# Retention layer with routed FFN on 8 cores: order and queues of the first loads, order of the first products, first projection in pieces

## The chip, the cores and the metric

The kernel runs on the 8 cores of one Trainium2 chip, one sequence of 4096 rows on each; the cores share no data. A core has TensorE (PE, matrix products into PSUM), VectorE (DVE), ScalarE (ACT), GpSimd (POOL), SyncE (SP, which only issues transfers here), and 16 DMA engines that serve the queues of SP, ACT and POOL. The metric is the device time in microseconds (us) of the slowest of the 8 cores; lower is better.

## The reference

For each sequence x (4096 x 1024): z = layernorm(x); q, k, v, g = z @ W (6144 columns in all, 1024 + 1024 + 2048 + 2048); q and k are rotated by tables of position; retention in 8 heads with a decay per head; a norm over each head's 256 values; then

```python
ret = out.transpose(0, 2, 1, 3).reshape(b, t, V_DIM)
normed = ((g - mu) * jax.lax.rsqrt(var + GN_EPS)).reshape(b, t, V_DIM)
gate = jax.nn.silu(hidden_states @ W_g)
proj_out = gate * normed @ W_proj
x = x + proj_out
```

After it comes an FFN: layernorm, the mean over the sequence chooses one of 8 experts, whose small down and up products (64 wide) are added to x. The change does not touch this second part.

## The kernel before

A core works through 32 tiles of 128 rows. All weights stay in SBUF as bf16: `w_sb` in 12 blocks nb = 0 to 11 of 512 columns (0, 1 are q; 2, 3 are k; 4 to 7 are v; 8 to 11 are the gate) and `wp_sb` (Wproj) in four quarters j. They are read as f32 from DRAM (2 MB a block) and cast by the transfer (1 MB a block written), which POOL's queue does. For a tile t: DVE takes the statistics of x (`ln1_bn`, `ln1_aggr`), POOL a power of the variance (`ln1`, L409 and L413), DVE writes z (`ln1_apply`, L899), PE transposes it (`tz`, L565; from tile 5 on a DMA does), ACT copies it to zT (`ev_zT`, L1277). `block_qkvg(t, nb)`, written (t, nb) here, is 8 products of 128x128 by 128x512 into one of three banks PA (L535); ACT takes each bank out (`ev_block`). `tq` and `tk` transpose the rotated q and k, `scores` forms kT by qT (L604), DVE multiplies by the decay mask (`masked`), `outputs` forms the result of two heads (L617, and L620 with the state U), `state` the update of U (L631, then DVE at L1012). DVE norms and gates it (`gn_stats`, `gn_aggr`, POOL's `gn` at L417 and L421, `gn_apply` L962, `gating` L969), `tg` transposes it to ggT (copied by ACT, L1302), and `block_proj(t, h)` is 16 products with `wp_sb` (L555); `x_add(t, h)` adds its bank to x (L977) and frees it.

Every engine runs its own list, written out by hand, and engines wait for one another on semaphores. The banks PA are taken in the order of `a_order()`, those of the transposes in the order of `t_order()`: a block waits until the one three places ahead of it is out of its bank. Steady state is tiles 4 to 30: in iteration i, PE does blocks 0 to 3 of tile i with the outputs of i-1 between, both projections of i-2, and blocks 4 to 11 with the states of i-1 and the scores of i.

The front is different. While weights still arrive, tiles 0, 1 and 2 go through each block together: (0,nb), (1,nb), (2,nb), with transposes, scores, outputs and states of these tiles put in at fixed places, and blocks 0 to 3 of tile 3 after the blocks named in `FRONT_QK` (L26): (3,0) and (3,1) after nb = 2, (3,2) after nb = 3, (3,3) after nb = 7. Then come blocks 4 to 10 of tile 3, tk(3), both projections of tile 0, (3,11) and the projections of tile 1. In this front `wp_sb` and other tiles lend their space: zT, q, k, v and the gate of tile 0 and the tables of tile 0 (tab0) lie in `wp_sb`, the tables of tile 1 (tab1) in zacc. So the quarters of Wproj are loaded late: quarter 3 waits for the gating of tile 0, and quarter 2, the last, for its transposes (L484 to L492).

The loads of the front: SP loads x0. ACT loads the identity, the constants `cst` and the triangle `tri`. POOL issues x1, x2, w0, w1, tab0, then does ln1(0), then x3, w2, tab1, w3, ln1(1), the tables of tile 2 (tabq, tabk), w4, w5, ln1(2) and so on (L435 to L463). From w6 on, a block's load waits until the one six places ahead has landed (L394 to L397):

```python
def load_w(nb):
    if nb >= 6:
        E.wait_ge(S[f"w_in{nb - 6}"], 16)
    E.dma_start(out=w_sb[:, nb], in_=d_w[:, nb]).then_inc(S[f"w_in{nb}"], 16)
```

Of the kernel before, what the change touches and what calls it, by code (L numbers as in the profile page):

```python
# [25 lines left out]
FRONT_QK = {2: (0, 1), 3: (2,), 7: (3,)}  # L26


def a_order():
# [5 lines left out]
    for i in range(3, NT + 2):  # L35
# [4 lines left out]
        if i < NT:  # L40
            order += [(nb, i) for nb in range(4, NB - 1)]
        if i == 3:
            order += [("p0", 0), ("p1", 0)]
        if i < NT:
            order += [(NB - 1, i)]
        if i == 3:
            order += [("p0", 1), ("p1", 1)]
# [8 lines left out]
def t_order():  # L56

    order = [("z", 0), ("z", 1), ("z", 2), ("q", 0), ("z", 3), ("k", 0), ("q", 1), ("k", 1), ("k", 2), ("q", 2),
# [25 lines left out]
def build_nc():  # L84
# [138 lines left out]
    names = ["cst", "id", "ld", "pows", "cset", "mask", "bnr", "cab",  # L223
# [76 lines left out]
    with contextlib.ExitStack() as stack:  # L300
# [5 lines left out]
        def _(E):  # L306
            E.dma_start(out=x_sb[0][:], in_=d_x[0]).then_inc(S["x_in0"], 16)

            def store_xp(t):
                E.wait_ge(S["xadd"], 2 * t + 2)  # L310
                E.dma_start(out=d_xp[t], in_=x_sb[t % 4][:]).then_inc(S[f"xp_out{t % 4}"], 16)
# [33 lines left out]

            E.wait_ge(S["kr"], 2)
# [46 lines left out]
        def _(E):  # L393
# [5 lines left out]
            def load_first_x(t):  # L399
                E.dma_start(out=x_sb[t][:], in_=d_x[t]).then_inc(S[f"xw{t}_in"], 16)  # L400

# [32 lines left out]

            load_first_x(1)  # L435
            load_first_x(2)
            load_w(0)
            load_w(1)
            E.dma_start(out=tab0, in_=d_tabs[0].rearrange("p q n -> p (q n)")).then_inc(S["tab0_in"], 16)
            E.wait_ge(S["cset"], 1)  # L440
            ln1(0)
            load_first_x(3)
            load_w(2)
            E.dma_start(out=tab1, in_=d_tabs[1].rearrange("p q n -> p (q n)")).then_inc(S["tab1_in"], 16)
            load_w(3)
            ln1(1)
            E.dma_start(out=tabq[:], in_=d_tabs[2, :, 0]).then_inc(S["tab2_in"], 16)
            E.dma_start(out=tabk[:], in_=d_tabs[2, :, 1]).then_inc(S["tab2_in"], 16)
            load_w(4)
            load_w(5)  # L450
            ln1(2)
            E.wait_ge(S["cst"], 32)
# [5 lines left out]
            E.wait_ge(S["cset"], 3)  # L458
            load_w(6)
            load_w(7)  # L460
            ln1(3)
# [61 lines left out]
        def _(E):  # L523
# [15 lines left out]
            def block_proj(t, h):  # L539
# [5 lines left out]
                if t == 0 and h == 0:  # L545
                    for j in range(4):
                        E.wait_ge(S[f"wp_in{j}"], 16)
# [9 lines left out]
                mm.then_inc(S["a_mm"], 1)  # L557

# [76 lines left out]

            E.wait_ge(S["id"], 16)
            tz(0)
            tz(1)
            for nb in range(NB):
# [950 lines left out]
```

## Time and profile before

| | |
|---|---|
| median of 3 runs | 1103.05 us (1101.35 to 1104.09) |
| profiled execution, span of the slowest core (core 6) | 1100.8 us |
| spans of the 8 cores | 1093.2 to 1100.8 us |
| PE busy | 1060.4 us, 96% |
| DVE, ACT, POOL busy | 67%, 37%, 16% |
| chain that ended last | PE 92%, DMA 4%, DVE 2% |

A busy PE is not PE at its peak, as products are pipelined. A product of 512 columns starts every 0.216 us at full clock (16 in 3.45 us) and counts as 0.379 us of its own. The median of the runs is 2.25 us above the span of the profiled execution.

### The profile page before, as it was taken

Reading aid. Unit: us, or ns where it says so; the run is one execution under the profiler, and the core shown is the slowest. Engines: PE = TensorE matmul, PEld = TensorE weight load, DVE = VectorE, ACT = ScalarE, POOL = GpSimd, SP = SyncE. Lnnn points to the kernel's source line nnn. Section 1 sums busy time; section 2 is a strip of 40 time slices with the busy share of each in tenths; the row PEclk is TensorE's granted clock in tenths of the full one; section 3 lists DMA queues with packets and bytes.
Section 4 is the critical chain, followed back from the end, with each engine's and each line's share of the span. In section 5 each row is a group of like instructions: output and inputs, shape, how many; then the busy total and the mean of one; then the engine's idle time right before and its main releaser. Section 6 shows DMA issues by size and latency. Waiting matters only on the chain.

```text
span 1100.8 us, 20054 instructions; the slowest of 8 cores (1093.2 to 1100.8 us)
## 1 busy us (share of the span) xinstructions
PE 1060.4 (96%) x5957; PEld 545.4 (50%) x5957; DVE 737.9 (67%) x1834; ACT 403.8 (37%) x736; POOL 177.1 (16%) x267
## 2 busy tenths in 40 slices
PE   3899998999999999999999999999999999999995
PEld 1355544544445545554444544554445455455773
DVE  3336666667677666666777766666677776667686
ACT  2364423333333333333333333333333333336772
POOL 5001011111111111011111111101111111111140
PEclk9999999999999999999999999999999999999897
DMA  9999532344443333434544333333444443229578
GB/s 193 188 185 169 94 105 77 87 107 106 106 106 89 89 79 84 102 89 106 106 106 104 81 95 81 84 94 98 107 106 106 100 84 96 68 68 324 203 305 308
DMA packets 171815, 134.35 MB, mean 122 GB/s; under 512 B 146110, under 2 KB 146238, under 8 KB 169664
## 3 DMA queue, kind: packets, MB, share of 16 engines
q1 hardware_dynamic: 167904, 112.49, 38.9%
q0 software_dynamic: 3376, 20.46, 10.4%
q8 instruction: 52, 0.85, 0.3%
q14 instruction: 51, 0.42, 0.2%
q10 hardware_dynamic: 432, 0.14, 0.1%
HBM read 82.98 MB, written 31.46 MB: 104 GB/s over the span
## 4 chain that ended last, share of the span: by engine, by line
PE 92%; DMA 4%; DVE 2%; issue 1%; POOL 1%; ACT 0%; DVEq 0%; POOLq 0%; ACTq 0%
PE PA L535 58%; PE PA L555 19%; PE PO L617 2%; PE PO L631 2%; PE PO L620 2%; DMA w_sb<-wqkvg 2%; PE PS L604 1%; DMA wp_sb<-wproj 1%; PE PT L591 1%; PE PA L828 1%; PE PT L565 1%; PE PA L850 1%; PE PO L850 1%; PE PS L828 1%; PE PO L780 0%
## 5 line engine op out<-in xcount | busy, mean ns | idle before, releaser
L535 PE MATMUL PA<-w_sb,zT 128*128 128x512 bf16 x2880 | 671.0, 379 | 4.6 <-ACT zT L1277 2.7
L535 PEld LDWEIGHTS PA<-w_sb,zT 128*128 128x128 bf16 x2880 | 278.4, 98 | 285.5 <-issue 5.4
L555 PE MATMUL PA<-wp_sb,aog 128*128 128x512 bf16 x992 | 221.0, 381 | 2.4 <-DMA wp_sb<-wproj 2.4
L1317 ACT ACTIVATE v_sb<-PA,dneg 128x256 bf16<-128x256 f32 x124 | 58.9, 475 | 329.4 <-PE PA L535 329.4
L1019 DVE TENSOR_TENSOR sT<-PS,mask 128x512 bf16<-128x512 f32 x64 | 44.2, 691 | 165.4 <-PE PS L604 165.3
L555 PEld LDWEIGHTS PA<-wp_sb,aog 128*128 128x128 bf16 x992 | 97.4, 98 | 114.2 <-issue 4.9
L1324 ACT ACTIVATE gate<-PA 128x512 bf16<-128x512 f32 x124 | 74.0, 597 | 141.5 <-PE PA L535 141.4
L947 DVE BATCH_NORM_STATS2 gst<-aog 128x6 f32<-128x256 bf16 x120 | 50.9, 425 | 79.6 <-ACT aog L1335 79.6
L1012 DVE SCALAR_TENSOR_TENSOR U<-U,dc,PO 128x256 bf16<-128x256 bf16 x240 | 99.4, 474 | 2.0 <-PE PO L631 1.7
L1335 ACT ACTIVATE aog<-PO 128x512 bf16<-128x512 f32 x120 | 70.9, 593 | 0.6 <-PE PO L620 0.6
L962 DVE TENSOR_SCALAR aog<-aog,gmv,grs 128x256 bf16<-128x256 bf16 x240 | 64.1, 340 | 2.4 <-POOL grs L421 2.4
L421 POOL TENSOR_TENSOR grs<-gve,nhalf 128x8 f32<-128x8 f32 x32 | 62.2, 1943 | 6.5 <-POOL gve L417 6.3
L409 POOL TENSOR_SCALAR r1t<-mv 128x1 f32<-128x1 f32 x32 | 7.2, 225 | 344.1 <-DVE mv L887 344.1
L617 PE MATMUL PO<-v_sb,sT 128*128 128x256 bf16 x248 | 60.8, 273 | 0.8 <-DVE U L1012 0.8
L620 PE MATMUL PO<-U,qT 128*128 128x256 bf16 x248 | 60.8, 273 | 0.0
L1312 ACT ACTIVATE qn<-PA 128x512 bf16<-128x512 f32 x58 | 34.6, 597 | 69.8 <-PE PA L535 69.8
L1319 ACT ACTIVATE v_sb<-PA,dneg 128x256 bf16<-128x256 f32 x124 | 58.0, 468 | 0.0
L417 POOL TENSOR_TENSOR gve<-gmv,e 128x8 f32<-128x8 f32 x32 | 15.0, 467 | 264.8 <-DVE gmv L955 264.8
L1312 ACT ACTIVATE kn<-PA 128x512 bf16<-128x512 f32 x58 | 34.6, 597 | 62.2 <-PE PA L535 62.2
L535 PE MATMUL PA<-w_sb,wp_sb 128*128 128x512 bf16 x192 | 47.5, 398 | 6.0 <-DMA w_sb<-wqkvg 6.0
L977 DVE TENSOR_TENSOR x<-PA,x 128x512 f32<-128x512 f32 x64 | 43.7, 683 | 9.1 <-PE PA L555 9.1
L948 DVE BATCH_NORM_STATS2 gst<-aog 128x6 f32<-128x256 bf16 x120 | 49.1, 409 | 0.0
(262 smaller groups left out, 987.1 us busy)
## 6 DMA issues: line engine op xcount, KB each, us to landing
x<-x SPq DMA_DIRECT2D x29, 512.0 KB, 3.9
xp<-x SPq DMA_DIRECT2D x28, 512.0 KB, 2.7
w_sb<-wqkvg POOLq DMA_DIRECT2D x12, 1024.0 KB, 40.4
w_sb<-xp SPq DMA_DIRECT2D x24, 512.0 KB, 12.4
out<-w_sb SPq DMA_DIRECT2D x24, 512.0 KB, 4.4
tabq<-tabs SPq DMA_DIRECT2D x29, 256.0 KB, 3.0
tabk<-tabs SPq DMA_DIRECT2D x29, 256.0 KB, 3.3
wp_sb<-wproj POOLq DMA_DIRECT2D x4, 1024.0 KB, 16.7
```

The source lines that it names most:

```text
L421: E.tensor_tensor(grs[:], gve[:], nhalf[:], ALU.pow).then_inc(S["grs"], 1)
L535: mm = E.matmul(PA[n % 3][:], zT_of(t)[:, k * 128:(k + 1) * 128], w_sb[:, nb, k, :], start=(k == 0), stop=(k == KF - 1))
L555: mm = E.matmul(PA[n % 3][:], g, wp_sb[:, vt, h * 512:(h + 1) * 512], start=(vt == 0), stop=(vt == 15))
L617: mm = E.matmul(PO[p % 2][:, hh * 256:(hh + 1) * 256], sT[:, h * 128:(h + 1) * 128], v_of(t)[:, h * 256:(h + 1) * 256], start=True, stop=( ...
L620: mm = E.matmul(PO[p % 2][:, hh * 256:(hh + 1) * 256], qT[:, h * 128:(h + 1) * 128], U[:, h * 256:(h + 1) * 256], start=False, stop=True)
L962: last = E.tensor_scalar(o, o, gmv[:, h, 0:1], grs[:, h:h + 1], ALU.subtract, ALU.mult)
L1012: last = E.scalar_tensor_tensor(u, u, dc[:, h:h + 1], kv, ALU.mult, ALU.add)
L1312: E.activation(full[:, (nb % 2) * 512:(nb % 2 + 1) * 512], PA[n % 3][:], AF.Copy).then_inc(S["a_ev"], 1)
L1317: E.activation(v_of(t)[:, h * 256:(h + 1) * 256], PA[n % 3][:, 0:256], AF.Copy, scale=dneg[:, h:h + 1])
L1319: E.activation(v_of(t)[:, (h + 1) * 256:(h + 2) * 256], PA[n % 3][:, 256:512], AF.Copy, scale=dneg[:, h + 1:h + 2]).then_inc(S["a_ev"], 1)
L1324: E.activation(gate_of(t)[:, (nb - 8) * 512:(nb - 7) * 512], PA[n % 3][:], AF.Silu).then_inc(S["a_ev"], 1)
L1335: E.activation(ao_of(t)[:, p * 512:(p + 1) * 512], PO[p % 2][:], AF.Copy).then_inc(S["ao"], 1)
```

## The change

- SP's queue takes over the small loads: x1 and x2 at once behind x0, x3 when w0 has landed, tab0 when w1 has, tab1 when w2 has, the tables of tile 2 when w3 has. POOL's queue issues w0, w1, w2 first, then w3 after ln1(0), w4 after ln1(1), w5 after ln1(2); ln1(3) now stands ahead of w6.
- `tri` gets a semaphore of its own. DVE does ln1_apply(0) ahead of the statistics of x1, and the statistics and z of tile 3 after the mask and ahead of small work on constants.
- PE multiplies the identity by itself, 34, 20 and 8 times ahead of tz(0), tz(1) and (0,0), into a bank that nobody reads.
- tz(2) goes ahead of (1,0), tz(3) after (2,1), and `FRONT_QK` becomes (3,0), (3,1) after nb = 1, (3,2) after nb = 2.
- (3,11) and scores(3,0) go ahead of the projections of tile 0. These are made in pieces by `first_proj`: the products with quarters 0, 1 and 3 of both halves, six products that nobody reads, then those with quarter 2.
- In DVE's iteration 4, x_add(2,0) goes ahead of the statistics of tile 5 and x_add(2,1) behind them, instead of before and after gn_apply; in iteration 3, masked(3,0) goes ahead of x_add(0,0) and x_add(0,1).

The diff, cut to its core:

```diff
-FRONT_QK = {2: (0, 1), 3: (2,), 7: (3,)}
+FRONT_QK = {1: (0, 1), 2: (2,), 7: (3,)}
...
-            order += [(nb, i) for nb in range(4, NB - 1)]
+            order += [(nb, i) for nb in range(4, NB)]
         if i == 3:
-            order += [("p0", 0), ("p1", 0)]
-        if i < NT:
-            order += [(NB - 1, i)]
-        if i == 3:
-            order += [("p0", 1), ("p1", 1)]
+            order += [("p0", 0), ("p1", 0), ("p0", 1), ("p1", 1)]
     return order
...
+            load_first_x(1)
+            load_first_x(2)
+            E.wait_ge(S["w_in0"], 16)
+            load_first_x(3)
+            E.wait_ge(S["w_in1"], 16)
+            E.dma_start(out=tab0, in_=d_tabs[0].rearrange("p q n -> p (q n)")).then_inc(S["tab0_in"], 16)
+            E.wait_ge(S["w_in2"], 16)
+            E.dma_start(out=tab1, in_=d_tabs[1].rearrange("p q n -> p (q n)")).then_inc(S["tab1_in"], 16)
+            E.wait_ge(S["w_in3"], 16)
+            E.dma_start(out=tabq[:], in_=d_tabs[2, :, 0]).then_inc(S["tab2_in"], 16)
+            E.dma_start(out=tabk[:], in_=d_tabs[2, :, 1]).then_inc(S["tab2_in"], 16)
...
-            load_first_x(1)
-            load_first_x(2)
-            load_w(0)
-            load_w(1)
-            E.dma_start(out=tab0, in_=d_tabs[0].rearrange("p q n -> p (q n)")).then_inc(S["tab0_in"], 16)
+            for nb in range(3):
+                load_w(nb)
             E.wait_ge(S["cset"], 1)
             ln1(0)
-            load_first_x(3)
-            load_w(2)
-            E.dma_start(out=tab1, in_=d_tabs[1].rearrange("p q n -> p (q n)")).then_inc(S["tab1_in"], 16)
             load_w(3)
             ln1(1)
-            E.dma_start(out=tabq[:], in_=d_tabs[2, :, 0]).then_inc(S["tab2_in"], 16)
-            E.dma_start(out=tabk[:], in_=d_tabs[2, :, 1]).then_inc(S["tab2_in"], 16)
             load_w(4)
+            ln1(2)
             load_w(5)
-            ln1(2)
-            E.wait_ge(S["cst"], 32)
+            E.wait_ge(S["cst"], 16)
             E.tensor_scalar(ct[:], cst[:, C_BNV:C_BNV + 8], EPS, None, ALU.add).then_inc(S["cset"], 1)
             E.wait_ge(S["cset"], 2)
             E.tensor_tensor(cA[:], ct[:], nhalf[:], ALU.pow).then_inc(S["bnr"], 1)
             E.wait_ge(S["pows"], 4)
             E.tensor_scalar(e2[:], e2[:], EPS, None, ALU.mult).then_inc(S["cset"], 1)
             E.wait_ge(S["cset"], 3)
+            ln1(3)
             load_w(6)
             load_w(7)
-            ln1(3)
             for nb in range(8, NB):
...
-                if t == 0 and h == 0:
-                    for j in range(4):
-                        E.wait_ge(S[f"wp_in{j}"], 16)
...
+            def first_proj():
+
+                n = A_SEQ[("p0", 0)]
+                for sem, val in ggT_done(0):
+                    E.wait_ge(S[sem], val)
+                for piece, rows in enumerate(((0, 1, 3), (2,))):
+                    if piece == 1:
+                        E.wait_ge(S["a_ev"], EV[(11, 3)])
+                        for _ in range(6):
+                            E.matmul(PA[(n + 2) % 3][:], ident[:], w_sb[:, 0, 0, :], start=True, stop=True)
+                    for j in rows:
+                        E.wait_ge(S[f"wp_in{j}"], 16)
+                    for h in range(2):
+                        if piece == 0:
+                            sem, val = a_free(n + h)
+                            E.wait_ge(S[sem], val)
+                        for vt in [4 * j + r for j in rows for r in range(4)]:
+                            mm = E.matmul(PA[(n + h) % 3][:], ggT[:, vt * 128:(vt + 1) * 128],
+                                          wp_sb[:, vt, h * 512:(h + 1) * 512], start=(vt == 0), stop=(vt == 11))
+                        if piece == 1:
+                            mm.then_inc(S["a_mm"], 1)
...
+            def keep_warm(n):
+
+                for _ in range(n):
+                    E.matmul(PO[0][:, 0:128], ident[:], ident[:], start=True, stop=True)
+
             E.wait_ge(S["id"], 16)
+            keep_warm(34)
             tz(0)
+            keep_warm(20)
             tz(1)
+            keep_warm(8)
...
+                elif nb == 0:
+                    tz(2)
                 block_qkvg(1, nb)
-                if nb == 0:
-                    tz(2)
-                elif nb == 2:
...
-                if nb == 2:
+                if nb == 1:
...
-            block_proj(0, 0)
-            block_proj(0, 1)
+            block_qkvg(3, 11)
+            scores(3, 0)
+            first_proj()
             tg(1, 0)
             tg(1, 1)
-            scores(3, 0)
-            block_qkvg(3, 11)
...
+            ln1_apply(0)
             ln1_bn(1)
-            ln1_apply(0)
...
+            ln1_stats(3)
+            ln1_apply(3)
...
+                    x_add(2, 0)
                     ln1_stats(5)
+                    x_add(2, 1)
...
-                if i >= 4:
+                if i > 4:
                     x_add(i - 2, 0)
...
-                    x_add(i - 2, 1)
+                    if i > 4:
+                        x_add(i - 2, 1)
...
+                        masked(i, 0)
                         x_add(0, 0)
                         x_add(0, 1)
-                    if i < NT - 1:
+                    elif i < NT - 1:
...
+            ev_block(3, 11)
             ev_g(1, 0)
             ev_g(1, 1)
-            ev_block(3, 11)
```

## Rows read from the trace of the kernel before

**Rows 1.** Cores: span, mean granted clock; the slowest and one other.

```profile
core 0: 1096.5 us, clock 0.990
...
core 6: 1100.8 us, clock 0.988
```

**Rows 2.** Stretch: length, engines' busy us, PEclk, DMA share, GB/s; core 6, steady state.

```profile
180.00:200.00 20.00, 20.00 (x105) 10.03 (x103) 16.27 (x46) 6.09 (x13) 4.39 (x6) 1.00 0.36 93
```

**Rows 3.** What PE waited for, 0 to 200 us: total us, times, longest.

```profile
PE PT L565 <- DVE z_sb L899: 12.3, 2, 10.7
PE PA L535 <- DMA w_sb<-wqkvg: 6.0, 2, 3.2
PE PA L535 <- ACT zT L1277: 2.7, 2, 1.4
PE PA L555 <- DMA wp_sb<-wproj: 2.4, 1, 2.4
```

**Rows 4.** Chain that ended last, around the first projections: start us, us, what.

```profile
112.05 13.09 DMA wp_sb<-wproj
...
125.56 8.75 PE PA L555 x32
...
137.38 6.91 PE PA L555 x32
```

**Rows 5.** Stretches again: core 6 after its wait for Wproj.

```profile
126.40:129.60 3.20, 3.20 (x9) 1.13 (x8) 0.35 (x1) 0.00 (x0) 0.00 (x0) 0.50 0.00 0
```

**Rows 6.** Stretches: core 1 after its wait for w2.

```profile
34.20:37.40 3.20, 3.20 (x18) 1.51 (x17) 0.00 (x0) 0.60 (x1) 0.50 (x1) 1.00 0.99 175
```

**Rows 7.** Stretches: core 7 after its wait for w2.

```profile
34.20:37.40 3.20, 3.20 (x9) 1.14 (x8) 0.00 (x0) 0.24 (x1) 0.50 (x1) 0.50 1.03 180
```

**Rows 8.** Stretches: core 6, the first transfers.

```profile
2.00:5.00 3.00, 0.00 (x0) 0.00 (x0) 0.13 (x1) 0.00 (x0) 2.54 (x5) 1.00 0.83 249
```

**Rows 9.** DMA queues, 0 to 4.2 us: packets, MB, share; x0's issue and landing.

```profile
q1 hardware_dynamic: 137, 0.52, 35.7%
...
x<-x SPq DMA_DIRECT2D x1, 512.0 KB, 3.7
```

**Rows 10.** DMA queues, 58 to 62 us (SP's q1, POOL's q0); x4's landing.

```profile
q0 software_dynamic: 73, 0.48, 70.5%
q1 hardware_dynamic: 64, 0.26, 20.6%
...
zacc<-x SPq DMA_DIRECT2D x1, 512.0 KB, 14.2
```

**Rows 11.** Timeline: start us, us, operation, [idle before]; z of tile 3, block (0,4).

```profile
26.81 0.69 DVE L879 BATCH_NORM_STATS2 bst<-x 128x6 f32<-128x512 f32 x1 [7.79 <-DMA x<-x]
...
29.88 0.81 DVE L899 TENSOR_SCALAR z_sb<-x,mv,r 128x1024 bf16<-128x1024 f32 x1 [1.34 <-POOL r L413]
...
53.82 3.62 PE L535 MATMUL PA<-w_sb,wp_sb 128*128 128x512 bf16 x16
```

**Rows 12.** Timeline and issues by line: w10's issue and landing.

```profile
49.43 0.53 POOL L397 DMA_DIRECT2D w_sb<-wqkvg  x1 [7.03 <-DMA w_sb<-wqkvg]
...
DMA to landing us min/median/max: 40.7/40.7/40.7
```

**Rows 13.** Chain that ended last: the start of (0,10).

```profile
92.21 1.73 PE PA L535 x8
```

**Rows 14.** Timeline: the copies of ggT of tile 1.

```profile
134.92 1.94 ACT L1302 ACTIVATE aog<-PT 128x1024 bf16<-128x1024 bf16 x2 [10.58 <-PE PT L565]
```

**Rows 15.** Timeline: iteration 4, from the projections of tile 2.

```profile
153.68 6.64 PE L555 MATMUL PA<-wp_sb,aog 128*128 128x512 bf16 x30
...
161.53 2.12 POOL L421 TENSOR_TENSOR grs<-gve,nhalf 128x8 f32<-128x8 f32 x1 [0.20 <-POOL gve L417]
...
166.65 1.89 PE L535 MATMUL PA<-w_sb,zT 128*128 128x512 bf16 x8 [1.65 <-DVE x L977]
...
169.92 0.38 PE L631 MATMUL PO<-v_sb,kr 128*128 128x256 bf16 x2 [1.39 <-DVE U L1012]
```

More of the change, by code:

```diff
@@ L56, in t_order @@
 def t_order():
-    order = [("z", 0), ("z", 1), ("z", 2), ("q", 0), ("z", 3), ("k", 0), ("q", 1), ("k", 1), ("k", 2), ("q", 2),
+    order = [("z", 0), ("z", 1), ("z", 2), ("z", 3), ("q", 0), ("k", 0), ("q", 1), ("k", 1), ("k", 2), ("q", 2),
              ("g0", 0), ("g1", 0), ("z", 4), ("q", 3), ("k", 3), ("g0", 1), ("g1", 1),
@@ L221, in build_nc @@
     PH = [PA[2], PS]
-    names = ["cst", "id", "ld", "pows", "cset", "mask", "bnr", "cab",
+    names = ["cst", "tri", "id", "ld", "pows", "cset", "mask", "bnr", "cab",
              "bst", "mv1", "r1t", "r1", "z", "rot1q", "qr", "rot1k", "kr",
@@ L307, in _, with load_first_x @@
             E.dma_start(out=x_sb[0][:], in_=d_x[0]).then_inc(S["x_in0"], 16)
+            def load_first_x(t):
+                E.dma_start(out=x_sb[t][:], in_=d_x[t]).then_inc(S[f"xw{t}_in"], 16)
             def store_xp(t):
@@ L397, in load_w @@
                 E.dma_start(out=w_sb[:, nb], in_=d_w[:, nb]).then_inc(S[f"w_in{nb}"], 16)
-            def load_first_x(t):
-                E.dma_start(out=x_sb[t][:], in_=d_x[t]).then_inc(S[f"xw{t}_in"], 16)
             def load_wp(j):
@@ L653, in _ @@
                     state(1, 1)
+                elif nb == 0:
+                    tz(2)
                 block_qkvg(1, nb)
-                if nb == 0:
-                    tz(2)
-                elif nb == 2:
+                if nb == 2:
                     tq(0)
@@ L1030, in _ @@
             ln1_apply(2)
-            E.wait_ge(S["cst"], 32)
+            E.wait_ge(S["cst"], 16)
+            E.wait_ge(S["tri"], 16)
             E.wait_ge(S["pows"], 4)
@@ L1144, in iteration @@
                     z_sum(1)
-            ln1_stats(3)
-            ln1_apply(3)
             rotq(0)
@@ L1338, in _ @@
             E.dma_start(out=cst[:], in_=d_cst).then_inc(S["cst"], 16)
-            E.dma_start(out=tri, in_=d_tri).then_inc(S["cst"], 16)
-            E.wait_ge(S["cst"], 32)
+            E.dma_start(out=tri, in_=d_tri).then_inc(S["tri"], 16)
+            E.wait_ge(S["cst"], 16)
             E.activation(ld, cst[:, C_DEC:C_DEC + 8], AF.Ln).then_inc(S["ld"], 1)
@@ L1357, in _ @@
                     ev_o(1, 2)
+                elif nb == 0:
+                    ev_zT(2)
                 ev_block(1, nb)
-                if nb == 0:
-                    ev_zT(2)
-                elif nb == 2:
+                if nb == 2:
                     ev_qT(0)
@@ L1380, in _ @@
                     ev_o(1, 1)
-                if nb == 2:
+                if nb == 1:
                     ev_zT(3)
```

## The prediction

> **What bounds the kernel now.** I read the spans of the cores first [rows 1]: core 6 ends at 1100.8 us, core 0, the next, at 1096.5. The time of a run is that of its slowest core, so the page is core 6's. The table by stretches [rows 2] shows TensorE (PE) busy for 20.00 of 20 us from 180 us on; what the change can save lies ahead of that, and after it each microsecond of PE's position carries through to the end. Its waits up to 200 us [rows 3] are 12.3 us for z_sb (10.7 of them before any work can start), 6.0 for weight blocks, 2.7 for zT, 2.4 for Wproj; then come two groups in iteration 4 [rows 15]. The chain [rows 4] goes through the last quarter of Wproj (issued at 112.05, landed 13.09 later) to the first projections.
>
> The clock is a second cost. Core 6 has a granted clock of 0.50 (1.2 GHz) after its wait at 126 us [rows 5]. After the wait for w2 at 34 us core 1 keeps 1.00 (2.4 GHz) and core 7 has 0.50 [rows 6, 7]. At half clock 3.4 us hold 1.7 us of work less: two projections of 32 products take 8.75 us at 125.56 and 6.91 us at 137.38 [rows 4], a difference of 1.84.
>
> **Part 1: loads.** The change moves x1, x2, x3 and the tables of tiles 0 to 2 (3 MB written) from POOL's queue to SP's, and the weights go first on POOL's. No byte is removed, and DMA is nearly full, so the later blocks can only come earlier by what DMA leaves unused at the start. Its share between 2 and 5 us is 0.83 [rows 8]: 3 x 0.17 = 0.5 us. That is what I give every block from w5 on; bounds 0 and, if the casting stream runs better without small loads in its own queue, 2 us.
>
> The order among the early ones does change. Two queues share: while x4 (zacc, 512 KB) loads from SP beside a weight block, 58 to 62 us show 73 packets of the weights' queue and 64 of SP's, about one for one, and x4 takes 14.2 us to land [rows 10] where x0 takes 3.7 [rows 9]. Up to 4.2 us SP's queue has moved 137 packets and POOL's none, as q0 is missing there [rows 9]; so x1 and x2, right behind x0, start ahead of w0 by a few tenths. They are 256 packets, 16 per DMA engine; some 3 or 4 per engine pass before w0's, the other 12 or 13 alternate with packets of weights at about 1 us a pair (64 packets of SP in 4 us over 16 engines [rows 10]). So x1 lands at about 10, w0 at 13 to 14, x2 at about 18.5, w1 at 20 to 21, x3 at 27.
>
> The Trainium skill, "DMA: Bandwidth & Descriptors", section "Queues, rings and completion order", says that each DMA engine takes turns between its queues a packet at a time; the trace agrees, as the 73 against 64 packets of [rows 10] show. It speaks against the change: w0 gets no precedence over x2, and x2 none over w0. I would give the weights no more than the half share by it; the sum here already goes by the rows.
>
> **Part 2: PE up to weight block 4.** PE now starts (0,4) at 53.82 [rows 11]. In the new order tz(2) stands ahead of (1,0), so x2 gates all but (0,0). From landing to a finished z takes 3.9 us: x3's statistics begin at 26.81, its ln1_apply at 29.88 and lasts 0.81 [rows 11]. z2 is ready at 18.5 + 3.9 = 22.4. Then tz(2) 0.45 and two blocks 3.46 (16 x 0.216). The idle ahead of it is over 4 us in spite of the 62 products on the identity (34 + 20 + 8; 8 transposes of that size take 0.45, so these take at most 7 us at half clock, all where PE now waits 10.7 us [rows 3], and cost nothing; without that cover the last 8 cost up to 0.9), so the clock will be low: +1.7. Block 0 ends at 28.0. From there: w1's three blocks 5.19, tz(3) 0.45, wait for its copy zT 1.4 [rows 3], (3,0) and (3,1) 3.46, w2's three with tq(0) 5.64, (3,2) 1.73, w3's three 5.19: 23.1, no weight wait among them, because the two blocks of tile 3 fill what is now a gap of up to 3.2 us [rows 3] ahead of a weight block. Block (0,4) starts at 51.1, 2.7 us earlier; 49.4 if the clock holds. tab0 and tab1 come at about 35 and 42 us by the 14.2 us of x4, ahead of tq(0) and tk(0), and SP's x4, now behind the wait for w3, is not due before that. POOL's ln1(3) now stands ahead of w6 and w7: it delays their issue by some 10 us, covered by four blocks already queued; without that cover a block costs about 7 us.
>
> **Part 3: the later blocks cap it.** w10 is issued at 49.43 and lands 40.7 later, at 90.1 [rows 12]; PE starts (0,10) at 92.21 [rows 13]: a slack of 2.1 us. Read in the same two views, w7 has the same, and the other blocks from w5 on have more. So whatever is won before them, PE can be at (0,10) no more than 2.1 + 0.5 = **2.6 us** earlier. Bounds of the front: 1.0 (x2 at 20.2) and 4.1 (the blocks come 2 us earlier and (0,4) starts at 49.4).
>
> **Part 4: first projection.** Now, from the end of tk(3): 2.4 us idle until wp2 [rows 3], 8.75 at partly half clock, two tg 0.89, scores 0.22, (3,11) 1.73, scores 0.22; proj(1,0) starts at 137.38, 14.2 us after 125.56 - 2.4 = 123.15 [rows 4]. New: (3,11) 1.73, scores 0.22, 24 products of the three landed quarters 5.18, six filling products 1.30, the last 8 products 1.73, two tg 0.89, scores 0.22 = 11.27. PE asks for wp2 8.4 us after tk(3)'s end, 6 us after it lands now; without that cover all 2.4 us come back. A new wait: the copies of ggT for tile 1 overwrite what first_proj reads, and (3,11) no longer stands between. ACT takes 1.94 for both from 134.92 [rows 14]; the projections end at 125.56 + 8.75 = 134.31 [rows 4], so the copies end 2.6 after it, and PE is ready after 0.89 + 0.22 = 1.1: wait 1.5. Sum 12.8, **1.4 us gained** on core 6. On a core that hardly waits for wp2 and keeps its clock it is a loss: 12.8 against 0.89 + 0.22 + 1.73 + 0.22 + 6.91 = 10.0, less its wait, say 0.3, or 2.5 us. Only the slowest core counts: were core 0 such a one, it would come from 1096.5 [rows 1] to 1096.4 with the front's 2.6, core 6 to 1096.8.
>
> **Part 5: x_add(2,·) in iteration 4.** It removes PE's wait of 1.65 us at 166.65. But the next wait, 1.39 us at 169.92 for DVE's state(3,0) [rows 15], hangs on another chain: DVE's statistics of tile 5, POOL's power for them, then its grs, 2.12 us from 161.53 [rows 15], gn_apply, ln2, gating, state. The first x_add now sits ahead of L879 and pushes POOL's chain by 0.6; the second (0.69) leaves the stretch after gn_apply. State ends at the same time within 0.1. PE starts proj(2) at 153.68 [rows 15], does 6.9 of it, three blocks and two states (5.6) until 166.2, and then waits until 169.8: one idle stretch of 3.6 us in place of two, 1.65 + 1.39. **Gain 0.1**, and the clock is at risk: a gap of about 3 us ahead of w2 took it down on core 7 and not on core 1 [rows 6, 7], and 2.4 us on core 6 [rows 3, 5]. I take a fall on the core that ends last: **1.7 lost**. Bounds 0 and 1.7.
>
> **Sum** against the profiled 1100.8: -2.6 - 1.4 - 0.1 + 1.7 = -2.4. The runs' median is 1103.05, 2.25 above that span; I keep the offset: 1103.05 - 2.4 = 1100.6.
>
> **Rivals.** A, the forecast, 1100.6. B: the same, but the stall of part 5 leaves the clock alone on the last core: -4.1, 1098.9. For it: core 1 kept 1.00 [rows 6]; against: 3.6 us is longer than any wait of [rows 3] but the first, and any of eight cores will do. C: the weights come up to 2 us earlier than the shares say and the cap of part 3 lifts: front 4.1, sum -3.9, 1099.1, or 1097.4 without the fall. Against: the share of 0.83 even before the weights flow [rows 8]. D: the change does little of what it says: the slowest core is one that does not wait for wp2 and the front brings 1 us; the small loads take turns with w0 to w5 and give nothing to what follows: -1.0 + 2.5 - 0.1 + 1.7 = +3.1 on a core of 1096.5 [rows 1], or 1099.6 of span, 1101.9 with the offset; up to 1103.5 if its front brings nothing and wp2 is not waited for at all. E, slower: x1 and x2 each take x4's 14.2 us one after the other behind x0: x1 at 19, x2 at 33.2, z2 37.1, block 0 done at 41.0, (0,4) at 64.1, 10.3 us late. With part 4 and 5 (+0.2) 1113.6. It decides by x2's landing: (0,4) starts 3.9 + 0.45 + 3.46 + 23.1 = 30.9 us after it, which is even at 22.9 and, with the +0.2, 3.3 us late at 26. Against it: x1 and x2 are queued before any weight packet exists, where x4 waited behind queued weights and only then took its 10 us.
>
> **How the numbers follow.** A 0.40, B 0.15, C 0.18, D 0.17, E 0.10. A change under 0.3%, 3.3 us, cannot be told from none. Faster by more: 0.11 of A, 0.14 of B, 0.17 of C: 0.42. Within: 0.27 of A, the rest of B and C, 0.15 of D: 0.44. Slower: 0.02 of A, 0.02 of D, E: 0.14. The range of 1096.5 to 1104.0 takes in A to D with the bounds of parts 1 to 5 and leaves out E and a few hundredths at the low end.
>
> **What would show it.** Landing of x2 near 18.5 and a PE wait for z_sb between (0,0) and (1,0); (0,4) at about 51; a short PE wait on w_sb at w7 or w10 that was not there; w11 landing about 0.5 us earlier; no wait on Wproj and a wait of 1.5 for ggT's copy (L1302) ahead of proj(1,0); a wait of some 3.6 us for U before state(3,2), L977 gone, with PEclk 0.5 after it. Wrong would make it above all weights that land much earlier (DMA not full after all), x2 past 23, or DVE's chain in iteration 4 shorter than I count.

## The result and the profile after

In one comparison of 20 runs each the changed kernel's median is 1105.08 us and that of before 1103.13 us. The ratio is 1.0018, 95% interval 1.0012 to 1.0025: about 2.0 us slower. That is within the 0.3% the prediction calls "same", but the forecast was 1100.6 and 1105.08 lies above the range's end of 1104.0. In the profiled executions the slowest core went from 1100.8 to 1104.7 us, and the others rose more [rows 1]. The spans of the cores after:

```profile
core 0: 1104.0 us, clock 0.988
...
core 6: 1104.7 us, clock 0.982
```

What PE waited for from 0 to 200 us, core 6 (total, times, longest):

```profile
PE PT L583 <- DVE z_sb L924: 11.8, 3, 7.8
PE PO L657 <- DMA ident<-ident_d: 5.0, 1, 5.0
PE PO L649 <- DVE U L1037: 3.3, 1, 3.3
PE PA L551 <- ACT aog L1332: 1.7, 1, 1.7
PE PA L534 <- ACT zT L1307: 1.4, 1, 1.4
```

The waits for weight blocks (6.0) and for Wproj (2.4) of [rows 3] are gone, as meant. In their place stand waits for z of tiles 1 and 3 (L924 writes z), one for the copy of ggT (L1332) and a longer one for the state (L1037). The chain that ended last shows what z waited for (start us, us, what):

```profile
1.62 16.62 DMA w_sb<-wqkvg
...
18.32 13.81 DMA x<-x
...
36.52 0.62 PE PT L583 x8
...
38.49 8.72 PE PA L534 x32
```

w0 is issued at 1.62 and lands 16.62 later, at 18.24. SP holds x3 back until then, and x3 lands at 32.13. The timeline has the same stretch by operation (start, length, [idle before]; L904 is the first half of a tile's statistics, L583 tz, L534 the products with w_sb):

```profile
10.19 0.69 DVE L904 BATCH_NORM_STATS2 bst<-x 128x6 f32<-128x512 f32 x1
...
18.55 0.69 DVE L904 BATCH_NORM_STATS2 bst<-x 128x6 f32<-128x512 f32 x1 [6.63 <-DMA x<-x]
19.76 0.80 DVE L924 TENSOR_SCALAR z_sb<-x,mv,r 128x1024 bf16<-128x1024 f32 x1
20.70 1.01 PE L583 MATMUL PT<-ident,z_sb 128*128 128x128 bf16 x8 [7.76 <-DVE z_sb L924]
...
32.29 0.69 DVE L904 BATCH_NORM_STATS2 bst<-x 128x6 f32<-128x512 f32 x1 [7.63 <-DMA x<-x]
...
56.13 3.62 PE L534 MATMUL PA<-w_sb,wp_sb 128*128 128x512 bf16 x16
```

Two gates are to be seen. x1 landed at 9.98, but its z is written only at 19.76: DVE's list has the statistics of tile 2 ahead of ln1_apply(1), DVE stands 6.63 us waiting for x2, and PE 7.76 us for z1. Block (0,0) is queued behind tz(1), so it starts at 22.36, though w0 landed at 18.24. Then tile 3: its x lands at 32.1, tz(3) starts at 36.52, and (0,4) at 56.13 where it started at 53.82 [rows 11]: 2.3 us late.

DMA queues up to 6.9 us (packets, MB, share), first after, then before:

```profile
q1 hardware_dynamic: 210, 0.79, 49.0%
q10 hardware_dynamic: 260, 0.09, 7.2%
```

```profile
q0 software_dynamic: 124, 0.48, 29.3%
q1 hardware_dynamic: 144, 0.52, 22.1%
```

POOL's queue q0 has moved nothing by 6.9 us in the changed kernel, 5.3 us after w0 was issued; SP's q1 has moved x0 (128 packets) and 82 packets more. Before, POOL's first transfer was x1, and q0 had moved it nearly whole. Up to 7.3 us the changed kernel's view has the first packet of q0:

```profile
q0 software_dynamic: 1, 0.01, 0.6%
```

Over the eight cores this packet starts at 5.8 to 7.4 us; before, q0's first one started at 4.2 to 4.6. The Trainium skill, "DMA: Bandwidth & Descriptors", section "Specifications", gives about 1 us to the first byte of a transfer that GpSimd issues; these traces do not agree with it, neither for w0 (some 5.6 us on core 6) nor, before, for x1 (2.7 us). Behind that first packet the two queues take turns: from 7.5 to 18.24 us they move 177 and 187 packets. The clock in the wait behind that (length, busy us of PE, PEld, DVE, ACT, POOL, granted clock, DMA share, GB/s):

```profile
13.00:18.00 5.00, 0.00 (x0) 0.00 (x0) 0.00 (x0) 0.00 (x0) 0.67 (x2) 0.50 1.05 192
```

The first projections and the copy that now gates those of tile 1 (L572 pieces, L564 the six products that nobody reads, L551 the projections of tile 1):

```profile
127.58 5.34 PE L572 MATMUL PA<-wp_sb,aog 128*128 128x512 bf16 x24 [0.16 <-issue]
132.76 1.46 PE L564 MATMUL PA<-w_sb,ident 128*128 128x512 bf16 x6
134.05 1.89 PE L572 MATMUL PA<-wp_sb,aog 128*128 128x512 bf16 x8
...
138.73 7.07 PE L551 MATMUL PA<-wp_sb,aog 128*128 128x512 bf16 x32 [1.67 <-ACT aog L1332]
```

The projections of tile 1 start at 138.73 against 137.38 [rows 4]: 1.35 late, so of the 2.3 about 1.0 was given back. In iteration 4 (L649 is the state), and the stretch behind it:

```profile
171.16 0.38 PE L649 MATMUL PO<-v_sb,kr 128*128 128x256 bf16 x2 [3.30 <-DVE U L1037]
171.38 3.41 PE L534 MATMUL PA<-w_sb,zT 128*128 128x512 bf16 x8
```

```profile
171.60:175.00 3.40, 3.40 (x10) 1.36 (x9) 2.78 (x5) 0.11 (x1) 0.00 (x0) 0.50 1.16 120
```

One wait of 3.30 us stands for the two of [rows 15], and eight products take 3.41 us at a clock of 0.50 where they take 1.89. State starts at 171.16 against 169.92: 1.24 late; the half clock adds 1.7, and from there PE is 2.9 us late for 800 us (the projections of tile 28 start at 989.04 and 986.12). The last 1.0 of the 3.9 between the two spans arises behind DVE's last sum (it starts at 1092.89 and 1090.08, still 2.8 apart), while the output is written, which the change does not touch.

The other cores lost more, in part because they had less to win. From the end of tk(3) to the projections of tile 1, where part 4 lies, the cores took 10.4 to 12.0 us before and core 6 alone 14.2; now all take 13.3 to 13.4. Core 0 lost 3.0 there, and its clock stayed low for 6.8 us from 168.8 on: its span rose by 7.5 us.

### The profile page after: what moved, and what is told of

Read it like the earlier page. It is cut to its first block, busy times and chain, and to the rows that moved or that the text cites. A ratio compares the mean times of both kernels' runs of the same rounds, so it can differ in the third digit from the quotient of the medians.

```text
span 1104.7 us, 20196 instructions; the slowest of 8 cores (1100.7 to 1104.7 us)
## 1 busy us (share of the span) xinstructions
PE 1066.4 (97%) x6025; PEld 551.5 (50%) x6025; DVE 737.8 (67%) x1834; ACT 403.8 (37%) x736; POOL 173.6 (16%) x260
## 4 chain that ended last, share of the span: by engine, by line
PE 92%; DMA 3%; DVE 2%; issue 1%; POOL 1%; ACT 0%; DVEq 0%; POOLq 0%; ACTq 0%; SPq 0%
PE PA L534 58%; PE PA L551 18%; PE PO L635 2%; PE PO L649 2%; PE PO L638 2%; DMA w_sb<-wqkvg 2%; PE PS L622 1%; DMA x<-x 1%; PE PT L609 1%; PE PT L583 1%; PE PA L875 1%; PE PA L853 1%; PE PA L572 1%; PE PO L875 1%; PE PS L853 1%
## 5 line engine op out<-in xcount | busy, mean ns | idle before, releaser
L534 PE MATMUL PA<-w_sb,zT 128*128 128x512 bf16 x2880 | 674.2, 380 | 1.4 <-ACT zT L1307 1.4
L534 PEld LDWEIGHTS PA<-w_sb,zT 128*128 128x128 bf16 x2880 | 279.5, 98 | 284.0 <-issue 5.1
L551 PE MATMUL PA<-wp_sb,aog 128*128 128x512 bf16 x960 | 212.3, 379 | 1.7 <-ACT aog L1332 1.7
L551 PEld LDWEIGHTS PA<-wp_sb,aog 128*128 128x128 bf16 x960 | 93.8, 98 | 108.6 <-issue 1.8
L1037 DVE SCALAR_TENSOR_TENSOR U<-U,dc,PO 128x256 bf16<-128x256 bf16 x240 | 99.4, 474 | 3.0 <-PE PO L649 2.7
L649 PE MATMUL PO<-v_sb,kr 128*128 128x256 bf16 x240 | 45.8, 274 | 3.3 <-DVE U L1037 3.3
## 6 DMA issues: line engine op xcount, KB each, us to landing
w_sb<-wqkvg POOLq DMA_DIRECT2D x12, 1024.0 KB, 35.6
```

The lines of the kernel that those rows point to most:

```text
L534: mm = E.matmul(PA[n % 3][:], zT_of(t)[:, k * 128:(k + 1) * 128], w_sb[:, nb, k, :], start=(k == 0), stop=(k == KF - 1))
L551: mm = E.matmul(PA[n % 3][:], g, wp_sb[:, vt, h * 512:(h + 1) * 512], start=(vt == 0), stop=(vt == 15))
L649: mm = E.matmul(PO[p % 2][:, hh * 256:(hh + 1) * 256], kr_of(t)[:, h * 128:(h + 1) * 128], v_of(t)[:, h * 256:(h + 1) * 256], start=True, ...
L1037: last = E.scalar_tensor_tensor(u, u, dc[:, h:h + 1], kv, ALU.mult, ALU.add)
```

## The experiments

Two names recur. "State(0,0)" is the start of the first state product, just behind block 8 of tile 0: the position of PE when the front is nearly over. "The interval" is the time from the start of tile 2's projections to that of tile 3's: 34.41 on all eight cores before. All ratios are to the kernel before on the same chip; the chips differ by some 3 us (e1 to e4 ran on one, e5 to e8 on another, e9 to e12 on a third, e13 and e14 on a fourth), so positions are compared within these groups where they can be.

| run | median, before beside it (us) | ratio, 95% interval |
|---|---|---|
| e1 front alone | 1099.51, 1100.44 | 0.9994 (0.9986 to 1.0003) |
| e2 first projection alone | 1101.57, 1100.44 | 1.0011 (1.0001 to 1.0020) |
| e3 x_add(2) alone | 1101.50, 1100.44 | 1.0009 (1.0000 to 1.0018) |
| e4 order of tile 3 alone | 1099.79, 1100.44 | 0.9991 (0.9982 to 1.0001) |
| e5 changed, x3 early | 1104.63, 1103.41 | 1.0011 (1.0002 to 1.0021) |
| e6 x_add(2), gap filled | 1103.25, 1103.41 | 1.0002 (0.9993 to 1.0011) |
| e7 pieces in place | 1100.38, 1103.41 | 0.9972 (0.9961 to 0.9983) |
| e8 e4 and e7 | 1099.88, 1103.41 | 0.9970 (0.9958 to 0.9981) |
| e9 changed, z1 first | 1104.90, 1100.59 | 1.0044 (1.0029 to 1.0058) |
| e10 changed, no identity products | 1103.62, 1100.59 | 1.0032 (1.0021 to 1.0044) |
| e11 e8 and e6 | 1097.23, 1100.59 | 0.9975 (0.9966 to 0.9984) |
| e12 e11 with the changed front | 1099.44, 1100.59 | 0.9988 (0.9979 to 0.9998) |
| e13 e12, both gates open | 1099.93, 1103.92 | 0.9969 (0.9958 to 0.9981) |
| e14 e11 again | 1100.15, 1103.92 | 0.9973 (0.9962 to 0.9984) |

### e1, e2, e3, e4: the parts one by one

e1 is the changed kernel with parts 4 and 5 as before. e2 is before with `first_proj` and (3,11) ahead of it. e3 is before with the moved x_add(2). e4 is before with only the place of tile 3's blocks changed:

```diff
-FRONT_QK = {2: (0, 1), 3: (2,), 7: (3,)}
+FRONT_QK = {1: (0, 1), 2: (2,), 7: (3,)}
...
-                if nb == 2:
+                if nb == 1:
                     tz(3)
```

> The changed kernel with its first projection and its iteration 4 put back as before: only the loads, the early order of DVE, PE and ACT and the products on the identity are changed. Theory 1 (the front is what loses): (0,4) starts near 56 us and (0,10) near 94.5 as in the changed kernel, 2.3 us later than before, and the time is 1.5 to 2.5 us above before. Theory 2 (the front is even, the loss is the clock that falls in iteration 4): (0,10) within 0.5 us of before's on most cores and the time within 1 us of before.

> Before with only the first projection in pieces, behind (3,11). Theory 1: no wait on Wproj, a wait of 1.7 us on ggT's copy; from the end of tk(3) to proj(1,0) 12.9 to 13.3 us. On a core that waited 2.4 us and lost its clock that is 1 to 1.4 us less than before, on one that kept its clock and waited 0.3 to 1.9 us it is 1 to 2.5 us more. The slowest core decides: time between 1 us less and 1 us more than before. Rival (the piecewise projection is a loss on every core): 1 to 2.5 us more.

> Before with only x_add(2,0) and x_add(2,1) moved in iteration 4. Theory 1: one wait of 3.3 us for U in place of 1.65 and 1.39, PE's position unchanged up to it, granted clock 0.5 for 3.4 us behind it on most cores, time 1 to 1.7 us above before. Theory 2, its rival: the stall does not touch the clock when the front is that of before, and the time is 0.1 us below before.

> Before with only tz(3), (3,0), (3,1) moved from behind weight block 2 to behind block 1, and (3,2) to behind block 2; loads, DVE and the rest as before. Theory 1 (the order was right and the queues wrong): z3 is there at about 30.7 us, PE works through the gap ahead of w2, the clock stays at 1.0 there, (0,4) starts 4 us earlier, and from w7 or w10 on PE is held by the weights, so that (0,10) is 2 us earlier: time 1.5 to 2.5 us below before. Rival (the gap is only moved, since z3 is late for tz(3) too): (0,4) within 1 us of before, time unchanged.

Measured as ratios: -0.0006, +0.0011 and +0.0009, together +0.0014 against the whole change's +0.0018, which agrees within the intervals of about 0.001 each. The front alone cannot be told from before: by time that is theory 2 of e1, and the 1.5 to 2.5 us of loss that theory 1 had said did not come. The first projection in pieces, forecast at 1.4 us of gain, loses 1.2. In e1 state(0,0) stands at 80.4 us on the mean of the cores, in e2 and e3, which keep the old front, at 79.0 and 79.8: the new front brings PE later. Yet the first projection starts at 122.8 in e1 and at 123.6 in e3: in e3 every core waits for the last quarter of Wproj there, 0.3 to 2.0 us, in e1 none more than 0.5. So before, this wait takes up PE's lateness; the changed kernel waits for no quarter, and nothing does. The sum of the parts therefore proves little of each. In e2 no core waits for Wproj or has its clock fall there, and still each takes 13.3 us from tk(3) to the projections of tile 1, core 2 for one (L569 the pieces, L548 the projections of tile 1):

```profile
124.89 5.34 PE L569 MATMUL PA<-wp_sb,aog 128*128 128x512 bf16 x24
...
136.03 7.07 PE L548 MATMUL PA<-wp_sb,aog 128*128 128x512 bf16 x32 [1.67 <-ACT aog L1317]
```

e3, with the old sequence, takes 10.4 to 12.1. In e3 seven cores had their clock fall near 165 us and an interval of 35.6 to 36.9; core 7 kept it and had 34.15. Core 6 of e3, its wait and the stretch behind it, whose mean clock of 0.66 says that the fall lies only partly inside it:

```profile
163.82 0.38 PE L631 MATMUL PO<-v_sb,kr 128*128 128x256 bf16 x2 [3.31 <-DVE U L1012]
```

```profile
164.00:167.40 3.40, 3.40 (x14) 1.53 (x13) 3.20 (x7) 0.67 (x2) 0.07 (x1) 0.66 0.75 145
```

e4 has state(0,0) at 78.9 on the mean, 1.5 us ahead of e1, and no fall of the clock at 34 us on any core, by an order alone, with no load moved. Its (0,4) starts at 49.6 on the mean, 2.0 and 2.8 us ahead of e2 and e3, but its (0,10) at 90.9 against 91.0 and 91.5: w10 lands at 90.2, 0.7 ahead of it, so there was little more to gain, as part 3 had it. The first projection starts at 123.5, where every core waits 0.6 to 2.7 us for Wproj. So the 1.5 to 2.5 us that its theory 1 promised did not come; 0.9991 cannot be told from 1.

### e5, e9, e10: what held the new front

e5 and e9 each open one gate; e10 takes the 62 identity products out.

```diff
             load_first_x(2)
+            load_first_x(3)
             E.wait_ge(S["w_in0"], 16)
-            load_first_x(3)
```

```diff
             ln1_aggr(1)
-            ln1_bn(2)
             ln1_apply(1)
+            ln1_bn(2)
```

> The changed kernel with x3 issued right behind x2 instead of behind w0's landing. Theory (in the changed front PE is gated by the landing of x3, 32.3 us, through z3 at 36.3): x3 lands before 27, PE does not wait at tz(3), (0,4) starts 2 to 4 us earlier than 56.1, and first_proj starts 1 to 3 us earlier than the changed kernel's, since it does not wait for wp2. Rival (the weights are what gates it, and they come later by one more small load ahead of them): (0,4) within 1 us of 56.1.

> The changed kernel with ln1_apply(1) ahead of the statistics of x2 in DVE's list. Theory (z1 at 20.6 us is late only because DVE waits for x2 first, but x3's landing at 32.3 gates PE later on, through tz(3)): z1 is there at about 14, tz(1) and (0,0) run before x2 has landed, (0,0) starts at w0's landing near 18 and not at 22.4, and (0,4) is within 1 us of the changed kernel's all the same. Rival (the 4 us at (0,0) carry through): (0,4) 2 to 4 us earlier and 2 us of time.

> The changed kernel without the 62 products of the identity by itself, whose result nobody reads. Theory (they cannot hold the clock over waits of 5 to 8 us, and what is lost there is hidden by the later gate, x3): clock low until some 25 us with or without them, (0,4) and the time within 0.5 us of the changed kernel's. Rival (they save half the clock's loss): 1 to 2 us more than the changed kernel.

e5, core 6:

```profile
25.74 0.69 DVE L904 BATCH_NORM_STATS2 bst<-x 128x6 f32<-128x512 f32 x1 [1.71 <-DMA x<-x]
...
33.50 0.61 PE L583 MATMUL PT<-ident,z_sb 128*128 128x128 bf16 x8
...
51.50 3.62 PE L534 MATMUL PA<-w_sb,wp_sb 128*128 128x512 bf16 x15
```

With x3 off w0's landing, tz(3) waits for nothing and (0,4) starts at 51.50 in place of 56.13. State(0,0) stands at 79.4 on that core where the changed kernel had 83.2, and at 80.2 on the mean of the cores against 81.7. The ratio of 1.0011 against 1.0018 agrees in direction, though the intervals overlap: the gate at x3 decides where (0,4) starts, but opening it leaves the kernel slower than before.

e9, core 0:

```profile
18.20 3.19 PE L534 MATMUL PA<-w_sb,wp_sb 128*128 128x512 bf16 x7 [3.27 <-DMA w_sb<-wqkvg]
...
35.23 0.61 PE L583 MATMUL PT<-ident,z_sb 128*128 128x128 bf16 x8 [1.22 <-DVE z_sb L924]
...
54.88 2.32 PE L534 MATMUL PA<-w_sb,wp_sb 128*128 128x512 bf16 x10
```

Block (0,0) starts 4 us earlier, at w0's landing, yet tz(3) still waits for x3 and (0,4) starts 19.65 us behind it, as in the changed kernel (36.52 and 56.13, 19.61). So the gate at x3 decided (0,4), and the one at z1 alone gave nothing (state(0,0) 81.9 on the mean, 81.7 in the changed kernel). e9's ratio lies above that of the changed kernel, which was not run on this chip; with only five runs I leave that open.

In e10 tz(3) starts at 34.86 and (0,4) 19.65 us later, at 54.51, as in the two kernels with the identity products. State(0,0) is at 80.6 on the mean, no later than the 81.9 of e9 on the same chip. The products bring nothing that can be measured in the time: PE stood idle from 13 to 18 us with them and without. On core 6 they make tz(0) faster, 0.61 us against 1.01 in e10, but tz(1), behind the wait, takes 1.01 in both.

### e6, e7: the two other parts, mended

e6 is before with x_add(2) moved and products that nobody reads in the gap. e7 is before with the first projection in pieces, at its old place and without the six filling products:

```diff
                     if i == 4 and nb == 6:
+                        E.wait_ge(S["sT"], 8)
+                        for _ in range(12):
+                            E.matmul(PS[:], ident[:], w_sb[:, 0, 0, :], start=True, stop=True)
```

```diff
-            block_proj(0, 0)
-            block_proj(0, 1)
+            first_proj()
             tg(1, 0)
             tg(1, 1)
             scores(3, 0)
             block_qkvg(3, 11)
```

> Before with x_add(2,0) and x_add(2,1) moved as in the change, and 12 products of 512 columns that nobody reads put ahead of state(3,2) in iteration 4, 2.6 us inside a stall of 3.3. Theory (the move is worth 0.1 to 0.3 us and its cost is the clock alone): proj(2,0) to proj(3,0) takes 34.15 us on all cores, as on the one core of the earlier run whose clock held, against 34.41 before and 35.8 with the fall; no granted clock of 0.5 near 167 us. Rival (the stall itself costs, the clock only comes with it): 35 us or more.

> Before with only the products of the first projection in pieces (quarters 0, 1, 3 of both halves, then quarter 2), at their old place ahead of tg(1), scores(3,0) and (3,11), without filling products. Theory (of the first projection only the place of (3,11) and the six fillers cost): no wait on Wproj, no wait on ggT's copy, from the projection's start to proj(2,0) 26.4 us on all cores, and its start follows PE and not wp2: 0.3 to 2.4 us earlier by core, 4 on a core that loses its clock there; time 0.5 to 2 us below before. Rival (wp2 lands late enough to be waited for by the second piece as well): time unchanged.

e6, core 6 (L738 are the filling products):

```profile
164.29 2.75 PE L738 MATMUL PS<-w_sb,ident 128*128 128x512 bf16 x12
167.75 0.38 PE L631 MATMUL PO<-v_sb,kr 128*128 128x256 bf16 x2 [0.71 <-DVE U L1016]
167.97 1.89 PE L535 MATMUL PA<-w_sb,zT 128*128 128x512 bf16 x8
```

The interval is 34.13 to 34.15 on all eight cores, with no fall of the clock in it: the move is worth 0.26 us (34.41 less 34.15), too little for the ratio of 1.0002 to show, and all that it cost in the changed kernel was the clock, 34.15 to 35.83.

e7, core 6:

```profile
124.87 7.07 PE L569 MATMUL PA<-wp_sb,aog 128*128 128x512 bf16 x32
...
134.88 7.07 PE L552 MATMUL PA<-wp_sb,aog 128*128 128x512 bf16 x32
```

The 32 products run through at 124.87 with no wait and no fall of the clock behind them. From tk(3) to the projections of tile 1 every core takes 10.0 us, where e2 took 13.3, and the time falls by 3.0 us. The three landed quarters are enough work to cover the last one. Block (3,11) ahead of them covered nothing; behind them it covers ACT's copies of ggT for tile 1. Of the 3.3 us between e2 and e7 the wait for these copies (1.67) and the six filling products (1.3) make up 3.0.

### e8, e11, e12: what can be put together

e8 is e4 with e7; e11 adds e6's move; e12 is e11 with the changed kernel's front (queues, identity products, DVE's order).

> Before with the earlier order of tile 3 (tz(3), (3,0), (3,1) behind block 1, (3,2) behind block 2) and the first projection in pieces at its old place; loads, DVE and iteration 4 as before. Theory (the order wins 1 to 2 us up to w10 and loses them again in the wait for wp2 unless the projection is in pieces): projection starts at 120.5 to 122 us, time 1.5 to 3.5 us below before, more than the sum of the two alone. Rival (the two do not add, PE is held by the weights up to w11 in any case): same as the pieces alone.

> Before with the earlier order of tile 3, the first projection in pieces at its old place, and x_add(2,0), x_add(2,1) moved with 12 products that nobody reads ahead of state(3,2). Theory: the parts add, projection's start to proj(2,0) 26.46 us, proj(2,0) to proj(3,0) 34.15, no fall of the clock between 40 and 1000 us on any core, 0.3 us under the version without the x_add part: 3 to 4 us below before. Rival: the version without it is as fast or faster.

> The same as the run beside it (pieces in place, x_add with filling products), but with the changed kernel's loads, DVE order and products on the identity under it, not before's. It asks what the new front is worth once wp2 is no longer waited for. Theory (the queues cost what they bring: w5 and later blocks land 0.5 us earlier, PE is 1 us later up to block 8): projection starts 0 to 1.5 us later than in the run beside it, time 0 to 1.5 us above it. Rival (the new front is worth 1 us or more): its projection starts earlier and its time is 1 us or more below.

e8 is no better than e7 by a measurable step: its first projection starts at 123.6 on the mean, not at the expected 120.5 to 122, and the gain is not more than the sum of the two but that of the pieces alone, as the rival had it. e11 has no fall of the clock on any core between 40 and 1000 us, and its profiled spans are 1091.7 to 1095.6; e14 repeats its ratio, 0.9973. It beats the kernel before, by 2.8 us where 3 to 4 were expected, and the changed one, whose interval lies wholly above its own. e12 loses 1.3 thousandths of that, 1.4 us, although w4 lands 1.1 us earlier on the mean (47.6 against 48.7). State(0,0) is at 80.8 on the mean against 78.8, and the first projection at 122.9 against 121.6. The new front costs something where no wait for Wproj takes it up; e11's has the new order of tile 3 and the old loads.

### e13: both gates open

e13 is e12 with the edits of e5 and e9; e14 is e11 again beside it.

> The kernel of e12 (the changed kernel's front, the first projection in pieces at its old place, the x_add2 move with products in the gap) with its two gates opened: x of tile 3 is issued right behind x of tile 2, and ln1_apply(1) stands ahead of the statistics of tile 2. Theory 1, the two gates are all that the front lost: (0,4) starts near 50 to 51 us on core 6, state(0,0) stands at 78.0 to 79.5 on all cores as in e11, the first projection starts by 122, and the time is that of e11 or up to 1 us better, ratio 0.9965 to 0.9975. Rival, the shared queues and TensorE's half clock cost something by themselves: the granted clock of the stretch 5 to 40 us stays at 0.81 to 0.90, state(0,0) spreads to 80.5 or later on some cores, and the ratio is 0.998 to 0.9995, no better than e12's 0.9988 by more than 0.5 us.

> The kernel of e11 again, beside e13 on the same chip: the front of before with only the order of tile 3's x changed, first projection in pieces in place, x_add2 moved with products in the gap. Expected 0.9970 to 0.9980 of before. Theory 1 of e13 puts e13 level with it or under it, the rival 1 to 2.5 us over it.

e13 against e14: 0.9969 and 0.9973, level. State(0,0) stands at 80.6 and 80.5 on the mean, the first projection at 123.1 and 124.0 (on this chip both later than theory 1 had said). What e12 lost to e11 is thus gone with the two gates, as far as two chips can be set side by side and within the intervals. The rival had the granted clock of the view right, 0.90 between 5 and 40 us on core 0, but no loss follows from it. The same view gives 1.00 for e14, and there the work says otherwise: tz(0) and tz(1) take 1.01 us each and the 16 products from 17.68 us on take 5.06, where 8 transposes take 0.61 and 16 products 3.62 further on. So e14 too began at half clock, and the view's 1.00 does not hold for its first 20 us. Core 6 of e13, PE's waits up to 120 us, and the start of (0,4):

```profile
PE PA L538 <- DMA w_sb<-wqkvg: 5.9, 3, 4.1
...
PE PT L583 <- DVE qr L942: 2.0, 1, 2.0
```

```profile
51.57 3.62 PE L538 MATMUL PA<-w_sb,wp_sb 128*128 128x512 bf16 x16
```

PE waits for weights again, as before the change, and for tile 0's rotated q, whose table now comes behind w1. (0,4) starts at 51.57, near the 51.1 of part 2, but by another path: (0,0) starts at 18.02, and the time won there goes into waits that part 2 did not have. And the front mended in this way buys nothing over e14's, which moves no load at all and changes one order: e14's (0,4) starts at 50.49.

## Why the prediction was wrong

Two terms of the sum failed: the front (-2.6; +2.3 on core 6) and the first projection (-1.4; +1.2 by e2's ratio).

- **Part 1, the early loads: the step that failed in the front.** "w0 at 13 to 14": w0 landed at 18.24. "x3 at 27": SP issues x3 only at w0's landing, so it carried that error and landed at 32.13. The forecast added up turns from about 4.2 us on for both queues; the row it used showed q0 empty until then [rows 9], which was no sign that w0 would start there. Its first packet started near 7.3, which is some 3 us of the error; why the rest was lost is not shown. x2 was right (18.5 forecast, landed at 18.39), and so was x1 (10 forecast, 9.98).
- **Part 2, the gates.** "x2 gates all but (0,0)" missed DVE's own order: z1 waits behind the statistics of tile 2, and (0,0) behind tz(1). So even (0,0) was gated by x2. And tz(3) was taken as free of a wait for x3, which cost the rest: "(0,4) starts at 51.1", measured 56.13. e5, with x3 freed, gave 51.50: the arithmetic of blocks behind the gates held, the landing it started from did not. That e13 gave 51.57 is luck for the forecast: it has waits for weights and for tile 0's q where part 2 had "no weight wait among them".
- **Part 1, the later blocks, and part 3, the cap.** "0.5 us" earlier for every block from w5 on: w4 landed at 47.7 in e1 against 48.6 to 49.2 in e2 to e4 (means of the cores), but from w7 on nothing was left of it, and w11 landed at 96.4 against 96.1 to 96.6. So this term was 0 at the end. The changed kernel came too late to reach the cap through w7 and w10 (no wait for w_sb); in e4 (0,10) starts 0.7 us behind w10's landing.
- **Part 4: the other step that failed.** "Wait 1.5": 1.67. "Sum 12.8": 13.3, so the gain on core 6 was 1.0 (14.2 less 13.3), not 1.4. "+2.5 on a core that hardly waits": 3.0 on core 0. The terms were near; what failed is "Only the slowest core counts". It held for one profiled execution, in which core 6 alone had a fall of its clock there. Seven cores lost 1.3 to 3.0, and which of eight ends last changes, so the median follows them: e2 alone is 1.2 us slower by its ratio, where 1.4 faster was forecast. Two things that the new sequence added made up most of that cost, the filling products and the wait for ggT's copies: without them the stretch takes 10.0 us on every core (e7) and not 13.3.
- **Part 5.** "One idle stretch of 3.6", measured 3.30; "gain 0.1", 0.26 in e6; "1.7 lost" to the clock, 1.7 on core 6. The mechanism was right. Rival B, that the clock holds, came true on core 5 alone in the profiled run.
- **The sum.** -2.6 - 1.4 - 0.1 + 1.7 was forecast; core 6 shows +2.3 - 1.0 - 0.1 + 1.7 = +2.9, with 1.0 more at the very end. On that core the front missed by 4.9 and part 4 by 0.4. By the ratios of e1, e2 and e3 the front missed by 1.9 (-0.7, with the old wait taking up part of its loss), part 4 by 2.6 (+1.2) and part 5 by 0.6 the other way (+1.0), each give or take 1 us. How the loss divides between front and part 4 in the median stays open to that extent; neither alone explains it. Mending the gate at x3 (e5) left the kernel 1.2 us slower than before, and putting the pieces in their old place without filling is what made it faster (e7; with the gap of part 5 filled as well, e12).
- **The rivals.** E had the sign and the place, a small load that comes late, but took x2 for it and set its point of decision there (22.9); the load was x3, the one that the change ties to a landing by a wait. D had the other half: cores that do not wait for Wproj lose some 2.5 us by part 4, and the small loads only take turns, so that what they give to the weights is about 1 us at w4 and nothing at w11.

## What to carry to other kernels

A load that is issued "when another has landed" inherits that one's whole delay: follow each wait of the issuing queue back to a landing that a trace shows, and each engine's own order from there to the product that needs it. Let work begin on what has landed (e7, 3.0 us), and before loads are moved, try the order of the work that waits for them (e4; by itself it does not show in the time). These two took no queue and no filling work. A part is judged by all eight cores, not by the one that came last in one profile. A later wait can take up what a part costs (e1), so try it also where that wait is gone (e12). Where a change merges two waits into one, look at the granted clock behind it; filling the gap with products that nobody reads kept it (e6), and products put ahead of a wait of 7.8 us did not (the changed kernel, 0.50 from 13 to 18 us).

## What was unexpected of the hardware

- A casting load issued from POOL at 1.62 us moved no packet up to 6.9 us, while SP's queue moved 82 packets behind x0. It is the start that is late, 5.8 to 7.4 us over the cores; the first packets then took 0.6 to 1.6 us each. Before, with a plain load first, the queue started at 4.2 to 4.6. Whether the cast, or the transfers of SP's queue beside it, makes the difference was not tried.
- A transfer of 512 KB written on SP's queue took 13.81 us (x3) beside the weights, as x4 did [rows 10]. The Trainium skill, "DMA: Bandwidth & Descriptors", section "Queues, rings and completion order", has each DMA engine take turns between its queues a packet at a time; the landing of x2, 18.5 as worked out from such turns and 18.39 in the trace, agrees. w0 (13 to 14 forecast, 18.24 measured) came later, as its queue started later than the working had it.
- After the same idle stretch of 3.3 us in iteration 4 the clock of the changed kernel fell on six cores for 3.4 us, on core 0 for 6.8 us, and on core 5 not at all. One stretch of idle time has not one price.
